# Twelve marked tables instead of eight in the first quarter of a recommendation tower, and the MLP's layers behind the end of list two

**Profile.** One profiled execution on the slowest core, in us unless ns is written; L12 is line 12 of the kernel. 1 busy time (PEld: TensorE's weight loads), 2 busy tenths in 40 slices (PEclk: granted clock), 3 DMA queues, 4 the chain that ended last, 5 costly groups with the idle time before them and its releaser, 6 DMA issues.

```text
span 149.1 us, 5517 instructions
## 1 busy us (share of the span) xinstructions
PE 135.1 (91%) x2404; PEld 117.3 (79%) x2404; DVE 91.7 (61%) x276; ACT 83.6 (56%) x183; POOL 85.9 (58%) x87
## 2 busy tenths in 40 slices
PE   5999799799786797999999998999999899999992
PEld 5866466367685666997989898799989799989991
DVE  2698499999999998999970953757048603000000
ACT  5716407989763429596453799045489844450031
POOL 1777777777779877877777778777774000000000
PEclk9999999999999999999999999999999999999999
DMA  4994455930111411100101411100151000040000
GB/s 152 314 268 130 118 104 101 262 85 12 18 18 24 99 22 24 13 13 13 15 15 18 103 36 24 17 17 15 17 115 24 9 7 4 4 103 12 9 4 1
DMA packets 9998, 8.81 MB, mean 59 GB/s; under 512 B 3173, under 2 KB 8661, under 8 KB 9974
## 3 DMA queue, kind: packets, MB, share of 16 engines
q1 hardware_dynamic: 6806, 5.07, 13.4%
q0 software_dynamic: 2592, 1.33, 7.4%
q10 hardware_dynamic: 576, 2.05, 3.9%
HBM read 6.67 MB, written 0.00 MB: 45 GB/s over the span
## 4 chain that ended last, share of the span: by engine, by line
PE 60%; SPq 14%; DMA 10%; ACT 10%; issue 4%; DVE 0%
PE bank L421 15%; PE bank L346 9%; PE bank L443 8%; SPq L305 8%; DMA table_sb<-in_tbl 7%; PE bank L405 7%; PE bank L371 5%; PE bank L492 4%; ACT diag L585 4%; ACT wgt L655 3%; DMA gram<-sums_raw 2%; SPq L300 2%; PE bank L469 2%; SPq L281 2%; PE bank L470 2%
## 5 line engine op out<-in xcount | busy, mean ns | idle before, releaser
L323 POOL DMA_INDIRECT emb<-in_tbl,idx x81 | 85.2, 1051 | 27.3 <-issue 24.4
L538 ACT ACTIVATE sums<-bank 128x432 f32<-128x432 f32 x32 | 17.0, 533 | 23.1 <-PE bank L421 23.1
L443 PE MATMUL bank<-sums,wgt 128*128 128x128 f32 x208 | 24.3, 277 | 1.6 <-ACT sums L538 0.8
L443 PEld LDWEIGHTS bank<-sums,wgt 128*128 128x128 f32 x208 | 23.5, 192 | 2.8 <-ACT sums L538 1.7
L585 ACT ACTIVATE diag<-emb_t 32x256 f32<-32x256 f32 (+1 forms) x48 | 24.1, 502 | 0.4
L371 PE MATMUL bank<-w_pairs,sums 128*128 128x352 f32 x52 | 18.0, 506 | 1.1 <-ACT v_or_prod L626 1.1
L626 ACT ACTIVATE v_or_prod<-bank 128x352 f32<-128x352 f32 x26 | 11.6, 465 | 12.0 <-PE bank L371 9.9
L421 PE MATMUL bank<-diag,prod 128*32 128x108 f32 x512 | 15.0, 263 | 2.4 <-issue 1.4
L748 DVE TENSOR_TENSOR v_or_prod<-v_or_prod 128x40 f32<-128x40 f32 (+18 forms) x71 | 16.8, 324 | 0.3
L371 PEld LDWEIGHTS bank<-w_pairs,sums 128*128 128x128 f32 x52 | 10.8, 211 | 7.8 <-issue 1.7
L793 DVE STREAM_TRANSPOSE emb_t<-emb 128x256 f32<-128x256 f32 (+3 forms) x24 | 8.0, 369 | 13.0 <-DMA emb<-in_tbl,idx 13.0
(11 more groups left out here) (99 smaller groups left out, 189.9 us busy)
## 6 DMA issues: line engine op xcount, KB each, us to landing
emb<-in_tbl,idx POOLq DMA_INDIRECT x81, 3.0
sums<-sums_raw SPq DMA_DIRECT2D x8, 160.0 KB
sums<-in_w_t ACTq DMA_DIRECT2D x2, 512.0 KB, 4.5
wt<-in_W_top SPq DMA_DIRECT2D x2, 512.0 KB, 8.6
ids_row<-in_ids_of SPq DMA_DIRECT2D x3, 312.5 KB
sums<-in_w_t ACTq DMA_DIRECT2D x1, 640.0 KB, 7.9
gram<-sums_raw SPq DMA_DIRECT2D x40, 8.0 KB
table_sb<-in_tbl SPq DMA_DIRECT2D x4, 156.2 KB
```

The lines of the kernel that those rows point to most:

```text
L323: nc.gpsimd.indirect_dma_start(out=emb[:, q, f * K:(f + 1) * K], out_offset=None, in_=tables[ORDER[f]], in_offset=bass.IndirectOffsetOnAxi ...
L443: nc.tensor.matmul(z2_bank[:, 0:P], wgt1[:, l, :], sums1[:, l, :], start=(l == 0), stop=False)
L538: nc.scalar.activation(sums1[:, :, n * G1 * NG:(n + 1) * G1 * NG].rearrange("p l (t g) -> p l t g", g=NG), sum1_banks[n % 3][:, 0:G1 * W1] ...
```

**Old kernel.**

| what | before |
|---|---|
| time, median of 3 runs | 153.74 us (152.14 to 153.91) |
| the profiled execution | 150.92 us, span 149.1 us |
| TensorE matmul (PE) busy | 135.1 us, 91% of the span |
| TensorE weight load (PEld) | 117.3 us, 79% |
| VectorE (DVE) | 91.7 us, 61% |
| GpSimd (POOL) | 85.9 us, 58% |
| ScalarE (ACT) | 83.6 us, 56% |
| TensorE's granted clock | 0.999 of full speed |

**Computes.**

```python
e = jnp.stack([tbl_0[ids[:, 0]], ..., tbl_25[ids[:, 25]]], axis=1)      # 512 x 26 x 32
x1 = jnp.einsum('bik,bjk,hij->bhk', e, e, W1) + b1[None, :, None]        # 128 outputs
x2 = jnp.einsum('bik,bjk,hij->bhk', x1, e, W2) + b2[None, :, None]       # 128 outputs
z = jnp.sum(jnp.concatenate([x1, x2], axis=1), axis=-1)                  # 512 x 256
h = jnp.concatenate([z, dense_ctx], axis=1)                              # 512 x 272
h = jnp.maximum(h @ W_top1 + b_top1, 0.0)
h = jnp.maximum(h @ W_top2 + b_top2, 0.0)
y = h @ W_top3
```

**Modification.** Quarter 0 marks twelve tables: fields 2, 3, 4 and 7 join, so that it gathers 14 fields instead of 18. Their tables, the one-hot matrix and their masked candidates lie in `prod_0`, which is free until the first products. Tables of 125 rows of ten are loaded in two pieces (112 and 13 partitions), and the ids of later quarters go to 128 partitions instead of 125. Spreading the ids contracts over all 128 partitions of a cleared tile. Six foldings precede the candidates instead of ten. ScalarE clears all of `diag` (VectorE cleared half of it). The masked candidates of quarter 0 are added in two parts, the four new tables first. The first and second layer of the MLP stand behind list two's last group and list one's seventh, and VectorE makes the next quarter's first group ahead of `relu_h1`.

```diff
-OF, NF, RP = 13, 9, 10
+OF, NF, RP = 2, 20, 10
-SMALL = list(ROWS)                 # eight tables
+SMALL = list(ROWS)                 # twelve: 2, 3, 4 and 7 besides
+PIECES = {125: ((0, 112), (112, 125)), 100: ((0, 100),)}
+RUNS = ((13, 5), (19, 3), (2, 3), (7, 1))
-NS, NSV = 5, 3
-NALL = NS + NSV
+NS, NSV, NSU = 5, 3, 4
+NALL = NS + NSV + NSU
-WARM_LOADS, WARM_LISTS = 6, 10
+WARM_LOADS, WARM_LISTS = 8, 10
-FETCH_AT, LAY_AT = 10, 17
+FETCH_AT, LAY_AT = 6, 14
...
+        prod_0 = sb("prod_0", [P, SQ * NP])
+        tables_0, hot_0, masked_u = 0, (NALL - NS) * RP * K, (NALL - NS) * RP * K + NALL * P
+        hot_first = prod_0[0:NA, hot_0:masked_u]
...
-        FIRST_AFTER, SECOND_AFTER, THIRD_AFTER = (True, 0), (True, 2), (False, 7)
+        FIRST_AFTER, SECOND_AFTER, THIRD_AFTER = (True, 3), (False, 6), (False, 7)
...
             for j, f in enumerate(SMALL):
-                n = ROWS[f] // RP
-                sp.dma_start(table_sb[0:n, j], tables[f].rearrange("(a b) k -> a (b k)", b=RP)).then_inc(tables_in, 16)
+                rows = tables[f].rearrange("(a b) k -> a (b k)", b=RP)
+                for a, b in PIECES[ROWS[f] // RP]:
+                    sp.dma_start(table_of(j)[a:b], rows[a:b]).then_inc(tables_in, 16)
...
+                sp.dma_start(ids_row[q][:].rearrange("a (f s) -> a f s", f=NS),
+                             bass.AP(ids_of.tensor, ids_of.offset + (SMALL[0] - OF) * B + q * P,
+                                     [[0, P], [B, NS], [1, P]])).then_inc(row_in[q], 16)
...
             for j, f in enumerate(marked(0)):
-                mm = nc.tensor.matmul(spread_ids(j), at(ident[0:NF], f - OF, (0, NA)), ids_small_f[:], start=True, stop=True)
+                mm = nc.tensor.matmul(spread_ids(j), at(ident[:], f - OF, (0, NA)), ids_small_f[:], start=True, stop=True)
...
             act.dma_start(w1_sb[:], w1).then_inc(w1_in, 16)
+            act.wait_ge(zero_made, 1)
+            clear(0, 0, P)
             w2_of(0)
-            act.wait_ge(zero_made, 1)
-            clear(0)
+            clear(0, P, CLEAR - P).then_inc(cleared, 1)
...
             for l in range(F):
+                if l == FETCH_AT:
+                    clear(2).then_inc(cleared, 1)
+                    clear(3).then_inc(cleared, 1)
...
+            nc.vector.memset(ids_small_f[:], 0.0).then_inc(small_cleared, 1)
...
-            marks_of(0)
-            nc.vector.memset(diag[:, 1], 0.0).then_inc(cleared, 1)
-            nc.vector.memset(at(prods[0], 2 * ONES, (2 * NP, SQ // 2), (1, 2)), 1.0)
...
-            fetch(0)
+            ones_of(0)
+            fetch_masked(0)
+            fetch_sums(0, 0, masked_first, RUNS[2:])
+            dve.wait_ge(fetch_done, 1)
+            nc.vector.memset(at(prods[0], 2 * ONES, (2 * NP, SQ // 2), (1, 2)), 1.0)
             first_group(0)
+            fetch_sums(1, 0, masked_0, RUNS[:2])
             marks_of(1)
+            ones_of(1)
             second_group(0)
             last_group(0)
...
+            first_group(1)
             for q in range(1, NQ):
-                first_group(q)
                 second_group(q)
                 last_group(q)
                 if q + 1 < NQ:
                     fetch(q + 1)
                 if q + 2 < NQ:
                     marks_of(q + 2)
+                if q + 1 < NQ:
+                    first_group(q + 1)
                 relu_h1(q - 1)
```

More of the change, by code:

```diff
@@ L19 @@
 M1, M2 = N1 // P, N2 // P
-OF, NF, RP = 13, 9, 10
-ROWS = {13: 1250, 14: 1000, 15: 1000, 16: 1250, 17: 1000, 19: 1250, 20: 1000, 21: 1250}
+OF, NF, RP = 2, 20, 10
+ROWS = {13: 1250, 14: 1000, 15: 1000, 16: 1250, 17: 1000, 19: 1250, 20: 1000, 21: 1250, 2: 1250, 3: 1250, 4: 1000, 7: 1000}
 SMALL = list(ROWS)
-NS, NSV = 5, 3
-NALL = NS + NSV
-WIDE = (0,)
-WARM_LOADS, WARM_LISTS = 6, 10
+PIECES = {125: ((0, 112), (112, 125)), 100: ((0, 100),)}
+RUNS = ((13, 5), (19, 3), (2, 3), (7, 1))
+NS, NSV, NSU = 5, 3, 4
+NALL = NS + NSV + NSU
+NMASK = NALL + NS * (NQ - 1)
+assert SMALL == [f + i for f, n in RUNS for i in range(n)] and len(SMALL) == NALL
+WARM_LOADS, WARM_LISTS = 8, 10
 NA = 125
-FETCH_AT, LAY_AT = 10, 17
+FETCH_AT, LAY_AT = 6, 14
 CLEAR = SQ * (F + 1) * NG // 2
@@ L45 @@
 assert sorted(ORDER) == list(range(F)) and all(FIRST[2] <= f < FIRST[2] + NA2 for f in SMALL[:NS])
-assert SMALL[:NS] == list(range(SMALL[0], SMALL[0] + NS)) and SMALL[NS:] == list(range(SMALL[NS], SMALL[NS] + NSV))
-assert FIRST[1] < SMALL[NS] and SMALL[-1] < FIRST[1] + NV
+assert all(FIRST[1] <= f < FIRST[1] + NV for f in SMALL[NS:NS + NSV]) and all(f < FIRST[0] + NU for f in SMALL[NS + NSV:])
 LIST1 = [0, 36, 72]
@@ L63, in marked @@
 def marked(q):
-    return SMALL[:NALL if q in WIDE else NS]
+    return SMALL[:NS if q else NALL]
 def until(q):
@@ L114, in build @@
         y_sb = early[0:1, :]
-        ids_small, ids_small_f = early[0:NF, 0:P].bitcast(I32), early[0:NF, P:2 * P]
+        ids_small, ids_small_f = early[0:NF, 0:P].bitcast(I32), early[:, P:2 * P]
         low_f, quot, quot_big, quot_rp = (
[L117 to L120, removed]
+            early[:, 2 * P + i * NMASK:2 * P + (i + 1) * NMASK] for i in range(4))
+        ids_row = [None, *(sb(f"ids_row{q}", [P, len(marked(q)) * P], I32) for q in range(1, NQ))]
+        prod_0 = sb("prod_0", [P, SQ * NP])
+        tables_0, hot_0, masked_u = 0, (NALL - NS) * RP * K, (NALL - NS) * RP * K + NALL * P
+        assert masked_u + NSU * RP * K <= SQ * NP
+        hot_first = prod_0[0:NA, hot_0:masked_u]
+        hot_of_quarter = [hot_first, *(r[0:NA].bitcast(F32) for r in ids_row[1:])]
         marks_sb = sb("marks_sb", [P, 2 + RP])
-        low_id = sb("low_id", [P, NF, NQ])
-        mask = sb("mask", [P, NF, NQ, RP])
-        table_sb = sb("table_sb", [NA, NALL, RP * K])
+        low_id = sb("low_id", [P, NMASK])
+        mask = sb("mask", [P, NMASK, RP])
+        table_sb = sb("table_sb", [NA, NS, RP * K])
         emb_t = sb("emb_t", [P, 2, NSLOT, SQ])
-        prod_0 = sb("prod_0", [P, SQ * NP])
-        v_or_prod_1 = sb("v_or_prod_1", [P, max(F * NCOL, SQ * NP + NALL * RP * K)])
+        v_or_prod_1 = sb("v_or_prod_1", [P, F * NCOL])
         vmat = v_or_prod_1[:]
@@ L139, in build @@
         wgt1 = sb("wgt1", [P, F + 1, P])
[L140 to L143, removed]
+        masked_0, masked_1, masked_2, masked_first = (
+            a[:, o:o + n * RP * K].rearrange("p (f b k) -> p f b k", f=n, b=RP) for a, o, n in (
+                (wgt1[:].rearrange("p a c -> p (a c)"), 0, NS + NSV), (emb_t[:].rearrange("p a f t -> p (a f t)"), 0, NS),
+                (v_or_prod_1, SQ * NP, NS), (prod_0, masked_u, NSU)))
         two_fields = sb("two_fields", [P, HALF2, P])
@@ L162, in build, with table_of @@
         w1_flat = w1_sb[:].rearrange("p a b -> p (a b)")
+        from_first_2 = w1_flat[0:NA, 0:NS * P]
+        def table_of(j):
+            o = tables_0 + (j - NS) * RP * K
+            return table_sb[:, j] if j < NS else prod_0[0:NA, o:o + RP * K]
         h1_sb = sb("h1_sb", [P, M1, P])
@@ L174, in build @@
         small_in = sem("small_in")
+        small_cleared = sem("small_cleared")
         small_cast = sem("small_cast")
@@ L257, in candidates @@
                 return bank[4 + j % 4][:, 0:RP * K]
-            return (bank[j] if j < NS else h1_bank)[:, 0:RP * K] if j <= NS else (z1_bank, z2_bank)[j - NS - 1][:, P:P + RP * K]
+            return bank[j][:, 0:RP * K]
         def h1_out(q, m):
@@ L332, in candidates_of @@
                 if q == 0:
-                    pe.wait_ge(tables_in, 16 * NALL)
+                    pe.wait_ge(tables_in, 16 * sum(len(PIECES[ROWS[f] // RP]) for f in SMALL))
                 pe.wait_ge(hot_ready, q + 1)
@@ L338, in candidates_of @@
                     pe.wait_ge(sum2_out, max(1, q - 1) * T2)
-                if q in WIDE and q > 1:
-                    pe.wait_ge(z2_ready, q - 1)
-                    pe.wait_ge(z1_ready, q - 1)
                 for j, f in enumerate(marked(q)):
@@ L345, in candidates_of @@
                     n = ROWS[f] // RP
-                    nc.tensor.matmul(candidates(q, j), hot_of_quarter[q][0:n, j * P:(j + 1) * P], table_sb[0:n, j],
+                    nc.tensor.matmul(candidates(q, j), hot_of_quarter[q][0:n, j * P:(j + 1) * P], table_of(j)[0:n],
                                      start=True, stop=True).then_inc(candidates_filled, 1)
@@ L464, in mlp_first @@
                     pe.wait_ge(h1_ready, q)
-                if q + 2 in WIDE:
-                    pe.wait_ge(masked_ready, until(q + 3))
                 for m in range(M1):
@@ L590, in lay_first @@
                 act.wait_ge(emb_turned, 3 * q + 2)
+                act.wait_ge(ones_made, 2)
                 lay(q, 0)
@@ L600, in w2_of, with clear @@
                 act.dma_start(w2_sb[:, ls], w2_t[:, ls]).then_inc(w2_in[c], 16)
+            def clear(i, o=0, n=CLEAR):
+                return nc.scalar.activation(at(diag[:], i * CLEAR + o, (1, n)), at(zero[:], 0, (0, n)), ACT.Copy)
             act.dma_start(w1_sb[:], w1).then_inc(w1_in, 16)
```

(104 more changed lines are left out.)

**Outcome.** Run time went up by 5.9%.

The changed kernel takes 160.07 us, the median of four runs (159.23 to 160.72); the kernel before took 152.94 us beside it. The ratio is 1.0594, with a 95% interval of 1.0539 to 1.0648: slower. The ratios in this text compare undisturbed executions only, so that a ratio can differ from that of the medians beside it.

What follows compares the result with a forecast made beforehand. The prediction took TensorE, busy for 91% of the span, to bound the kernel. A first list 2.7 us later, less 1.2 us of gram-copy waits, made at most +1.5 us: 155.0 us, range 152.6 to 157.4.

Steps and rivals of the forecast that it cites:

- The sum for the first list: Ahead of the first list: more TensorE work, less the wait for the tables, starts the list about 2.7 us later.
- 1.9 us of spreading ids: TensorE ahead of the first list: spreading ids for four more tables adds about 1.9 us to 3.8 us.
- The wait for the tables would go: TensorE ahead of the candidates: its 1.1 us of idling until the tables land may go.
- Four more tables cost 2.3 us of candidates: TensorE ahead of the first list: choosing candidates from four more tables adds about 2.3 us to 4.6 us.
- a faster start of TensorE: Ahead of the first list: the longer warm-up may speed TensorE up earlier, making the sum a little less than +1.5 us.
- TensorE's work alone is what bounds the way to the first list: Whole kernel: TensorE, busy 91% of the span, bounds it; only its added work and removed waits count.
- TensorE's wait for the gram copies: Quarters' lists: with the MLP behind list two's end, the copies land some 3.7 us earlier and 1.2 us of waiting goes.
- The clears on ScalarE: Ahead of the first list: clears moved to ScalarE fall into TensorE's choosing of candidates and cost nothing.
- VectorE's 13.0 us of waiting for gathers: VectorE's waits on gathers: four fewer gathers shorten the 13.0 us, but TensorE does not wait there.
- The relu fitted: List one: the relu, 0.69 and 0.43 us, fits behind two groups of the list.
- The slower ending: Table loads: 576 KB more at 130 GB/s land 4.4 us later, TensorE idle until then; about 159 us, over 2% slower.

**Why the prediction was wrong.**

It forecast 155.0 us, 0.8% slower, with a chance of 0.07 for over 2% faster and 0.23 for over 2% slower; the kernel got 5.9% slower. The main cause is the way to the first list, which starts 7.0 us later (45.91 instead of 38.88 us); the rest, 2.8 us, is the MLP's new place among the lists. (Below, candidates are the matmuls that choose rows out of the marked tables, and foldings the 26 that fold the layers' weights; both stand ahead of the first list.)

**The sum for the first list had the wrong terms.** The prediction added TensorE's work for four more tables, 1.9 us of spreading ids and 2.3 us of candidates, took off a wait for the tables of 1.1 us, and came to 2.7 us; its terms as they stand make 3.1. The measured terms are others: the tables 0.3 us later, the candidates 4.4 us longer, the four foldings that now stand behind them 2.4 us, together 7.0 us.

- *The wait for the tables would go.* It grew from 1.1 to 6.3 us. The tables still landed near 17.8 us, but only six foldings stood ahead of the candidates instead of ten, and TensorE came to them at 11.6 us instead of 16.5: the spreading, which the prediction made 1.9 us longer, took 2.9 us in 24 passes where 16 had taken 3.8 us, behind a longer warm-up. The prediction had allowed for a faster start of TensorE as a gain; but ahead of a transfer that ends at a fixed time a faster TensorE only waits longer.
- *Four more tables cost 2.3 us of candidates.* At full clock that was right: 6.6 to 6.7 us instead of 4.6. In the changed kernel they took 8.96 us, because the granted clock fell during the 6.3 us of idling and stood at 0.52 of full speed (1.2 GHz) for the first 4.8 us of the candidates. With idle multiplications put into the wait the clock stayed at 1.00 and the first list came 2.1 us earlier. (The Trainium skill, "TensorE: Matmul & The Clock Gate", Part 1, says that TensorE's clock is halved when it has been idle and is given back by activity. This trace agrees: 1.00 ahead of the idling, 0.52 behind it, and 1.00 again from 22.6 us.)
- *TensorE's work alone is what bounds the way to the first list.* That was half of the picture. In the changed kernel the chain that ended last does run through TensorE's candidates and foldings. But a second chain is nearly as long: with the candidates moved behind sixteen foldings TensorE waited for no table and the last folding ended some 9 us earlier, yet the first list started only 3.1 us earlier, at 42.81 us. Of the 7.0 us, 3.9 are still there, and they lie in VectorE's work behind the tables, which the prediction did not look at: masking four more tables (2.1 us), adding in two parts (5.1 instead of 3.2 us), and the laying of ones that it used to do while it waited for the tables. From first masking to the end of the last group VectorE worked 22.9 us without a pause, where the kernel before took 18.0. With the MLP back at its old place as well, taking 2.1 us out of that stretch brought the first list 1.9 us nearer to the candidates, with TensorE's work untouched. So the sum should have been made a second time, along a chain through another engine: tables, candidates, VectorE's masking and groups, ScalarE's laying of `diag` (the lists' weights), list.

**The MLP's place.** The prediction said that TensorE's wait for the gram copies (the rearranged sums of list two), 1.2 us, would go, and nothing would come in its stead. The wait went. But without the MLP among them the lists run into idle time of TensorE for which the profile shows no releaser: 4.6 us in quarters 1 to 3 instead of 0.35. With the MLP and VectorE's order put back to their old places the kernel took 157.50 us instead of 160.07, and from first list to end 110.3 us instead of 113.0. Put alone into the kernel before, the two made it 1.9% slower, and that stretch 113.4 instead of 110.2 us. The trace of the kernel before gave the sign: in quarter 0, where no MLP stands among the lists, it has two such pieces (chain that ended last: start us, us):

```profile
43.65 0.50 issue
...
46.51 1.38 issue
```

What these pieces are can be read from the traces, where each packet of the instruction queue has its time. Counted in the trace of the changed kernel, for the four longest in quarters 1 to 3:

| TensorE stops, us | for, us | matmuls and weight loads before it | last instruction packet ended, us | TensorE goes on, us |
|---|---|---|---|---|
| 82.33 | 1.15 | 1985 = 193 + 7 x 256 | 82.27 | 83.48 |
| 107.50 | 0.68 | 3009 = 193 + 11 x 256 | 106.68 | 108.17 |
| 110.63 | 1.55 | 3265 = 193 + 12 x 256 | 110.70 | 112.18 |
| 134.26 | 1.02 | 4289 = 193 + 16 x 256 | 133.90 | 135.28 |

All 35 such stops of 0.2 us or more among the lists, in the traces of all eight kernels, stand at 193 plus a multiple of 256, and end 1.2 to 1.6 us behind the end of a packet of 16,384 bytes. The idle multiplications put 96 more instructions ahead of the lists, and the stops came at the same counts, so 96 instructions earlier in the lists. So they belong to TensorE's stream of instructions and not to a place in the lists, and the likely reading is that TensorE waits for its next 256 instructions: it passed 256 in 2.4 to 2.7 us ahead of each of the changed kernel's stops, and in about 4 us where a layer of the MLP stands among them, with no stop behind it. The profile names no such wait, and no run moved these boundaries alone; VectorE's order was not parted from the MLP's place in these runs either.

**What was right.** The clears on ScalarE cost nothing: the last two ran from 11.95 us for 3.2 us, while TensorE idled (and not, as forecast, while it chose candidates). VectorE's 13.0 us of waiting for gathers vanished, and TensorE, as forecast, had no wait on them to lose; no run took the fewer gathers alone. The relu fitted: TensorE's weight loads wait for it for 0.2 us in all. The slower ending that the prediction named, tables landing at 22 us with TensorE idle until then, did not happen; its 159 us came near the measured time for another reason.

**What is left open.** With the candidates behind sixteen foldings and the MLP back, the twelve tables still cost 3.0% (155.81 us). In that kernel the wait of 7.2 us ahead of the first list puts the clock down once more, and the first 64 matmuls of list one take 3.1 us instead of 1.8. And with idle multiplications in the wait for the tables the time stayed at 160.70 us although the first list came earlier, since the stretch behind it grew by 1.8 us; 1.2 us of that are longer stops of the kind above, the rest was not found.

**What to carry to other kernels.**

Cost a change at the wait that ends last, engine by engine: more work behind a late transfer counts on every engine of the chain from that transfer on, even where the engine in question is only 61% busy over the span. Speeding up or shortening what stands ahead of a transfer gave idle time here and, on TensorE, a lower clock just when the data came; put independent work there instead. And before a block of larger matmuls is taken out from among many small ones, look for a stretch of the same trace where the small ones already run alone, and count the instructions between its stops.

**What the runs showed of the hardware.**

- Twelve tables landed when eight had: near 17.8 us with 576 KB more. The DMA engines were busy at a mean share of 1.00 from 11.6 to 17.8 us, at 233 GB/s, where the kernel before had 0.40 from 12 to 16.5 us, at 123 GB/s. Loads of 125 partitions had become loads of 112 and 13, and the ids' loads 128 partitions wide; no run took that alone.
- Long runs of small matmuls on TensorE stop for 0.2 to 1.65 us with nothing in the profile that they wait for, in every kernel here, and hardly where larger matmuls stand among them: seven times in the changed kernel, three times in the kernel before. Each stop falls where a multiple of 256 matmuls and weight loads has gone by since the last one.
- The instruction queue moved 0.31 MB in 19 packets, 16 KB each, and each of the stops ended 1.2 to 1.6 us behind one of them. The Trainium skill, "Runtime: NRT & Kernel Launch", "Instruction fetch mechanics", says that engines stream their instructions in such blocks and that crossing one is mostly hidden. Of the 19 crossings in the changed kernel twelve were hidden and seven cost 6.3 us together.
